# ScalarE issues the loads of x and the stores of rows and values in the projections

### What is the reference?

```python
Q = (x @ Wq + bq).reshape(B, S, H, Hd)      # K and V the same; B, S, H, Hd = 4, 2048, 16, 16
scores = jnp.einsum('bqhd,bkhd->bhqk', Q, K) * scale + alibi[None]
attn = jax.nn.softmax(scores, axis=-1)
out = jnp.einsum('bhqk,bkhd->bqhd', attn, V).reshape(B, S, D) @ Wo + bo
x = layernorm(x + out)
P = x @ U1                                  # rank 64
Q = gelu(P @ V1 + b1) @ U2
x = layernorm(x + Q @ V2 + b2)
```

### What does the change do?

All four loads of x after the first batch entry, all stores of rows, and the stores of values of batch entries 0 to 2 are issued by ScalarE, in its own queue, between its copies. The store of the last entry's values stays with SyncE, after the loads of head 2's first pass. ScalarE issues the store of one half of the rows after the second tile of the next half, and the values of the entry before after the transposed copies of the next one. The waits before each DMA are the same.

```diff
+        def store_rows(act, b, i):
+            n, c = HALVES[i]
+            act.wait_ge(full_ready, b * QK + (i + 1) * NB)
+            act.dma_start(rows[b * H + c * HH:b * H + (c + 1) * HH, n, :, :], full[i][:, :]).then_inc(rows_stored[i], 16)
...
         def add_bias(act, b):
             for i, (n, c, j) in enumerate(tiles):
+                if j == 1 and i > NB:
+                    store_rows(act, b, i // NB - 1)
                 if j == 0 and b > 0:
...
@@ the program of SyncE
-                first_phase["load_next_x"](sp, 1)
-                first_phase["store_rows"](sp, 0)
                 load_rows(0)
                 load_rows(1)
                 sp.wait_ge(ones_set, 8)
                 store_parts(0)
-                first_phase["store_values"](sp, 0)
                 load_pass1(0)
-                first_phase["load_next_x"](sp, 2)
                 load_rows(2)
                 store_parts(1)
                 load_pass1(1)
-                first_phase["store_rows"](sp, 1)
                 sp.wait_ge(ramps_in, 32)
                 load_pass2(0)
                 store_parts(2)
                 load_rows(3)
-                first_phase["store_values"](sp, 1)
-                first_phase["load_next_x"](sp, 3)
                 load_pass2(1)
-                first_phase["store_rows"](sp, 2)
-                first_phase["store_values"](sp, 2)
                 load_max(0)
                 load_pass1(2)
-                first_phase["store_rows"](sp, 3)
-                first_phase["store_values"](sp, 3)
+                first_phase["store_values"](sp, B - 1)
                 load_rows(4)
...
@@ the program of ScalarE
                 for b in range(B):
                     first_phase["copy_xT"](act, nc.scalar.copy, b, 1)
+                    if b + 1 < B:
+                        first_phase["load_next_x"](act, b + 1)
+                    if b > 0:
+                        first_phase["store_values"](act, b - 1)
                     first_phase["add_bias"](act, b)
+                    first_phase["store_rows"](act, b, 2 * KC - 1)
```

More of the change, by code:

```diff
@@ L109, in projections, with load_x @@
         tiles = [(n, c, j) for n, c in HALVES for j in range(NB)]
-        def load_x(sp, b):
+        def load_x(eng, b):
             for t in range(0, NT, NT // 4):
-                sp.dma_start(x_sb[:, t:t + NT // 4, :], x[b, t * P:(t + NT // 4) * P, :].rearrange("(t p) d -> p t d", p=P)).then_inc(x_in[t * 4 // NT], 16)
+                eng.dma_start(x_sb[:, t:t + NT // 4, :], x[b, t * P:(t + NT // 4) * P, :].rearrange("(t p) d -> p t d", p=P)).then_inc(x_in[t * 4 // NT], 16)
         def load_inputs(sp):
@@ L124, in load_inputs, with load_next_x, store_values @@
             sp.dma_start(bv_rows[:, :], biases["v"].partition_broadcast(P)).then_inc(constants_in, 16)
[L126 to L140, removed]
+        def load_next_x(act, b):
+            act.wait_ge(transposed, b * XG)
+            load_x(act, b)
+        def store_rows(act, b, i):
+            n, c = HALVES[i]
+            act.wait_ge(full_ready, b * QK + (i + 1) * NB)
+            act.dma_start(rows[b * H + c * HH:b * H + (c + 1) * HH, n, :, :], full[i][:, :]).then_inc(rows_stored[i], 16)
+        def store_values(eng, b):
+            eng.wait_ge(v_ready, (b + 1) * VG)
+            eng.wait_ge(ones_set, 1)
+            eng.dma_start(v_rows[b * H:(b + 1) * H, :, :].rearrange("h p n -> p h n"),
                          v_sb[:, :, :, :].rearrange("p h t w -> p h (t w)")).then_inc(v_stored, 16)
```

### Where does the old version spend its time?

One profiled execution on the slowest core, in us unless ns is written; L12 is line 12 of the kernel. 1 busy time (PEld: TensorE's weight loads), 2 busy tenths in 40 slices (PEclk: granted clock), 3 DMA queues, 4 the chain that ended last, 5 costly groups with the idle time before them and its releaser, 6 DMA issues. The chain is left out here.

```text
span 2919.2 us, 65780 instructions
## 1 busy us (share of the span) xinstructions
PE 2838.9 (97%) x27008; PEld 1292.0 (44%) x27008; DVE 2604.6 (89%) x2644; ACT 2424.4 (83%) x4488; POOL 481.6 (16%) x494
## 2 busy tenths in 40 slices
PE   8989899999999999999999999999999999999987
PEld 5544344444444444444444444444444444445665
DVE  1359899999999999999999999999999999975776
ACT  2218899999999999999999999999999999995443
POOL 3000111111111111111111111111111111003543
PEclk9999999999999999999999999999999999999999
DMA  5656323333333333333333333333333333224441
GB/s 194 209 195 201 115 91 94 97 96 97 98 96 100 102 102 102 101 100 94 100 100 93 95 97 98 98 97 98 102 102 102 101 101 100 83 79 125 130 127 53
DMA packets 203568, 318.45 MB, mean 109 GB/s; under 512 B 24400, under 2 KB 135632, under 8 KB 194800
## 3 DMA queue, kind: packets, MB, share of 16 engines
q1 hardware_dynamic: 203280, 314.40, 34.8%
HBM read 203.69 MB, written 110.10 MB: 107 GB/s over the span
## 5 line engine op out<-in xcount | busy, mean ns | idle before, releaser
L659 DVE TENSOR_REDUCE b_chunk_max<-pair 128x1 f32<-128x1024 f32 x2048 | 2372.8, 1220 | 85.2 <-PE pair L508 82.3
L624 ACT ACTIVATE b_probs<-pair 128x512 f32<-128x512 f32 x4096 | 2214.9, 595 | 182.1 <-PE pair L535 66.6
L535 PE MATMUL pair<-b_q,b_k 54*128 54x512 f32 x4096 | 1288.0, 540 | 21.9 <-ACT b_probs L624 14.8
L547 PE MATMUL pair<-b_probs,b_v 128*32 128x256 f32 x16384 | 1297.3, 391 | 0.0
L508 PE MATMUL pair<-b_k,b_q 54*128 54x512 bf16 x4096 | 796.9, 387 | 12.0 <-DVE b_chunk_max L659 11.1
L535 PEld LDWEIGHTS pair<-b_q,b_k 54*128 54x128 f32 x4096 | 658.4, 190 | 81.5 <-ACT b_probs L624 65.1
L508 PEld LDWEIGHTS pair<-b_k,b_q 54*128 54x128 bf16 x4096 | 195.0, 93 | 831.5 <-issue 814.9
L547 PEld LDWEIGHTS pair<-b_probs,b_v 128*32 128x32 f32 x16384 | 329.1, 108 | 510.0 <-issue 355.3
L709 POOL TENSOR_TENSOR b_neg_parts<-b_neg_max,b_zeros 128x16 fp32r<-128x16 f32 x64 | 14.2, 221 | 2149.6 <-DVE b_neg_max L653 2149.6
L1081 ACT ACTIVATE b_probs<-pair,c_b_col 128x512 f32<-128x512 f32 x128 | 77.4, 686 | 59.8 <-PE pair L1042 58.5
L245 DVE TENSOR_TENSOR a_v<-pair,a_bv_rows 128x256 f32<-128x256 f32 x64 | 24.1, 419 | 95.2 <-PE pair L203 82.5
(11 more groups left out here) (54 smaller groups left out, 919.1 us busy)
## 6 DMA issues: line engine op xcount, KB each, us to landing
fine_parts<-b_fine SPq DMA_DIRECT2D x64, 512.0 KB, 14.0
b_k<-fine_parts SPq DMA_DIRECT2D x128, 256.0 KB
rows<-a_full SPq DMA_DIRECT2D x16, 1024.0 KB
b_row<-rows SPq DMA_DIRECT2D x64, 256.0 KB, 14.2
coarse_parts<-b_coarse SPq DMA_DIRECT2D x64, 256.0 KB, 10.8
v_rows<-a_v SPq DMA_DIRECT2D x4, 4096.0 KB, 26.3
b_q<-coarse_parts SPq DMA_DIRECT2D x128, 128.0 KB
b_k<-coarse_parts SPq DMA_DIRECT2D x128, 128.0 KB
```

Source lines behind the costliest of these rows:

```text
L535: nc.tensor.matmul(scores2[slot % XB], exact(k2[par][a:a + R2, t * P:(t + 1) * P]), exact(q2[par][a:a + R2, j // 2 * N:(j // 2 + 1) * N]), ...
L547: last = nc.tensor.matmul(out_ps[32 * j:32 * j + VW, half * VH:(half + 1) * VH], v2[head % 2][:, t * VW:(t + 1) * VW], probs[:, t % PR, j ...
L624: nc.scalar.activation(probs[:, t % PR, j * N:(j + 1) * N], scores2[slot_of(head, b) % XB], ACT.Exp).then_inc(slot_read, 1)
L659: nc.vector.tensor_reduce(chunk_max[head % 2][:, c:c + 1], scores1[c % 2][:, :], AX.X, ALU.max).then_inc(chunk_read, 1)
```

### How long did it take before?

| what | value |
|---|---|
| timed executions, median | 2921.59 us |
| profiled execution, its own time | 2921.09 us |
| its span | 2919.2 us |
| TensorE matmul busy | 2838.9 us, 97% |
| VectorE busy | 2604.6 us, 89% |
| ScalarE busy | 2424.4 us, 83% |
| GpSimd busy | 481.6 us, 16% |
| DMA moved | 318.45 MB, mean 109 GB/s |
| values stored (`v_rows<-a_v`) | 4 DMAs of 4096 KB, median 26.3 us from issue to landing |
| rows stored (`rows<-a_full`) | 16 DMAs of 1024 KB |
| x loaded in the projections (`b_probs<-L_attn_x`) | 16 DMAs of 512 KB, median 8.6 us from issue to landing |

### Did it help?

The kernel needs nearly the same time, 0.46% more.

| | before | after |
|---|---|---|
| timed executions, median | 2920.96 us | 2934.66 us |
| range of five | 2920.19 to 2923.09 us | 2933.38 to 2936.52 us |
| ratio, 95% interval | | 1.0046 (1.0031 to 1.0060) |
| span of the profiled execution | 2919.2 us | 2932.8 us |
| TensorE busy | 2838.9 us | 2845.5 us |

What follows compares the result with a forecast made beforehand. TensorE was taken to set the pace in the projections. Savings of 11.1, 2 and 3 us made 16 us, less 3 us for blocked issues or late values: 13 us faster, 2908.5 us, range 2897 to 2920 us.

Steps and rivals of the forecast that it cites:

- The early values store: Third batch entry: store issued by ScalarE at some 108 us; saves 11.1 us of TensorE's wait and 2 us of slow clock.
- 3 us for blocks that outlast the four banks, or for values that land late: Deduction of 3 us for ScalarE's DMA issues outlasting the bank ring, or values landing late in the second batch entry.
- The cover of 7 us: Projections: the ring of four banks keeps TensorE supplied for 7 us while ScalarE is blocked in an issue.
- The way to the other side: ScalarE blocked 13.90 us in three later batch entries, 21 us beyond the banks, against 13 won: 2930 us; slower, chance 0.10.
- the old gap: Third batch entry, 145 to 160 us: TensorE busy 3.9 of 15 us, clock at 0.50, waiting behind the values store.
- Half of the 7.1 us at the start of head 2 comes back: Start of head 2: SyncE is late with the row maxima; a lighter queue was expected to return 3 us.
- 13 us are there to be won: Whole kernel: net gain forecast, 16 us of savings less 3 us for blocked issues or late values.
- SyncE's fixed order is what makes the store late: Third batch entry: values store issued only at 137.95 us, because SyncE put it behind the operands of the first heads.

### Why was the prediction wrong?

The main cause of the 13.7 us is that ScalarE, whose copies empty the banks that TensorE fills, stood in DMA issues while tiles waited: it stood idle for 40.4 us in the second and third batch entry. TensorE lost 20.6 us to it in three waits of 4.9, 10.2 and 5.5 us, against 11.1 us (10.6 and 0.5 us) for a late values store in the kernel before. TensorE's slow clock behind the gaps adds 5.0 us of busy time in the two entries, and 2.3 us are won at the start of head 2. Two changes of the kernel show the cause. With nothing but the loads of x given back to SyncE, no issue of ScalarE took over 2.51 us, the waits on ScalarE were gone and the kernel took 2925.0 us instead of 2934.7 us. In that run ScalarE issued a rows store in 0.58 us while SyncE stood for 15.5 us in its loads of x, so it is the issuer's own queue that holds an issue. With x early on SyncE and a second, unused load of the same 2 MB put into ScalarE's queue, the time rose from 2917.0 to 2934.3 us, issues of 17.0 and 18.3 us came up, and TensorE waited 22.5 us for ScalarE.

Point by point:

- *The early values store removes VectorE's wait of 12.7 us, 11.1 us of TensorE's and 2 us of slow clock.* Half right. VectorE's wait did go. But the store was forecast at some 108 us and came at 124.4 us, since the four loads of x ahead of it held ScalarE for 9.4 us; its own issue then took 8.0 us, and it landed 43.6 us after its issue began. It landed at 168.0 us and was in time only because TensorE came to the values at 168.7 us, against 139.9 us in the kernel before. A store issued early is also not a store landed early: with the values stores alone moved to ScalarE it was issued at 106.8 us in 0.4 us and took 46.7 us to land, against 16.8 us before, and 9.1 of TensorE's 11.1 us of waiting remained (2928.2 us). The forecast read the moment of the issue and took the landing for granted.
- *3 us for blocks that outlast the four banks, or for values that land late.* This is the term that failed: it measured 20.6 us of waits, with slow clock behind each of them on top. The parts of it were in the profile. The loads of x had taken SyncE 13.9 us to issue behind a values store, and the banks cover about 7 us. The rows of after confirm the cover: 10.8, 17.4 (9.4 + 8.0) and 13.9 us of blocked issues cost TensorE 4.9, 10.2 and 5.5 us, so 6 to 8 us were covered each time. The cover of 7 us was right; wrong was to treat as an exception what the change makes the rule in two of three entries: 2 MB of x and 4 MB of values in one queue right before tiles.
- *The way to the other side, given with the chance of 0.10 for slower: three blocks of 13.9 us, 21 us in all, against 13 us won, 2930 us.* That is what happened, in two entries instead of three: 20.6 us, and 2934.7 us. The mechanism was right. That the waits came so near to 21 us is in part luck, since the blocks were 10.8, 17.4 and 13.9 us long and the fourth entry had none. What it left out is the slow clock behind the blocks: the 2 us that it counted as won in the old gap were lost again behind the new ones, and 5.0 us more.
- *Half of the 7.1 us at the start of head 2 comes back.* It fell to 4.8 us. Right in size, and small.
- *13 us are there to be won.* Shown for the projections, not for the kernel. With rows and values on ScalarE and x early on SyncE the projections ended 13.5 us earlier than in the kernel before; but TensorE then stood for 11.3 us before the first block of head 0, and the whole kernel took 2917.0 us, 4.7 us less than before. The trace doesn't name what ended that wait. SyncE issued head 0's row maxima at 199.0 us, behind loads of operands that were themselves slow to issue, and the block began 22.8 us later, against 11.2 us in the kernels before and after. So a transfer of SyncE's queue is the likely one; that is argued, not shown.
- *SyncE's fixed order is what makes the store late.* Right, and it holds with less in that queue too: with the values stores put back into SyncE's order, and all else as changed, the second entry's store was issued at 157.4 us, TensorE waited 29.5 us, and the kernel took 2938.0 us. The other divisions of these DMAs that were run gave 2925 to 2938 us; only the one that also moved x forward in SyncE's order went below the kernel before.

### What carries over to other kernels?

An issue of a DMA is an instruction that can last 10 us or more when the queue it feeds is backed up, so a compute engine whose copies others wait for should issue only what its own queue takes at once. Read the issue durations of the queue in the profile before moving DMAs, and if they are long, reckon with the new issuer standing as long when it is given the same transfers: its consumer waits for that time less what the buffers between them cover, and TensorE pays for the slow clock behind each gap. And a transfer moved earlier is worth only what its landing moves: look at what else the DMA engines carry in the new place, and at the next transfer that the saved time runs into.

### What did the runs show of the hardware?

An issue was held by what stood ahead in its own queue. In the second entry, behind 4 MB of values in ScalarE's queue, the next rows store took 0.59 us to issue, 8.6 us later; with 2 MB more ahead it took 10.8 us in the changed kernel and 17.0 us with the second load of x, 5.5 and 5.1 us after the values store. The other queue did not share the block: during ScalarE's 13.9 us from 137.2 us on in the changed kernel, SyncE issued twelve small loads in 0.36 to 1.36 us each.

The amount ahead was not all. Behind 4 MB alone in the fourth entry, some 10 us after the values store, the same rows store took 0.58 us in the changed kernel, 2.51 and 2.74 us in the two with x on SyncE, and 8.03 us with the second load of x. The four loads of x took ScalarE 3.0 us at 62.9 us and 9.4 us at 114.9 us in one and the same kernel. No run separates what else makes an issue long.

The queues were backed up while the DMA engines were, on average, mostly idle. In the kernel with x early on SyncE, while TensorE stood before head 0, the windows show this (the last three columns are the granted clock, the mean share of the 16 DMA engines and GB/s), and the timeline of SyncE an issue of 7.59 us in the same stretch:

```profile
210.00:215.00 5.00, 0.39 (x2) 0.10 (x2) 1.27 (x2) 0.00 (x0) 0.00 (x0) 0.77 0.13 53
215.00:220.00 5.00, 0.00 (x0) 0.00 (x0) 0.00 (x0) 0.00 (x0) 0.00 (x0) 0.50 0.29 98
```

```profile
210.17 7.59 SPq L394 DMA_DIRECT2D b_q<-coarse_parts  x1
```

A share of 0.13 is 2 of 16 engines' worth. The Trainium skill, "DMA: Bandwidth & Descriptors", section "Why a DMA increments its semaphore by 16 and not by 1", says that a DMA is spread over the largest number of engines up to 16 that divides the slowest dimension of both sides, and on the lowest-numbered ones. By that rule the operand loads that begin with a dimension of 2 (the doubled `partition_broadcast(2)`, the two rows of a ramp) would all queue on the same two engines, and every 4 MB store, which needs all 16, would end with those two. The share of 0.13 would fit this, though 0.29 followed it, and so would the landing times of 43.6 and 46.7 us; but the trace gives only the mean over the engines, and no run changed the shape of a load, so it stays open.
